# Two layers over a sparse 8192 x 8192 adjacency matrix: partial sums kept back in DRAM, one more pair of direct groups, and zeros found in halves

## The edit

- `DIRECT_GROUPS` of strip 3 goes from 4 to 6: two code groups fewer (80) and two direct groups more (50).
- In group 0, tiles 2 and 3 have whole relus; tile 3's ranks go to `part_ps` and wait for `part_ready`. `partial_copy` is in two halves around the second relu of tile 1.
- In groups whose tile 0 has half relus (direct ones and group 0), the zeros of the group two ahead are found in two halves: relu, half of the zeros, relu, other half.
- The direct sums of strips 1 to 6 no longer go into x1 by way of `end_own`. POOL stores `partial_t` in DRAM (`partials`), and loads the six back at the end of the first phase into room that is free by then. DVE adds them in `sums_out`, both chunks now being DVE's (ACT's part is gone). `end_own` is four plain transposes.
- `end_h1t`, `end_support`, `end_own` and the steps of ACT that belong to them are a group sooner. `x1_mix` is gone: `lin_x` adds `x_all` to the linear part in group 14 of the strip itself, and `x1_add` follows `x1_scale`; the DVE steps behind them are a group sooner.
- ACT waits for `biases_ready` 1 before the first counts, and for 2 before the loop.

```diff
-DIRECT_GROUPS = (0, 2, 4, 4, 6, 8, 10, 12)
+DIRECT_GROUPS = (0, 2, 4, 6, 6, 8, 10, 12)
@@ whole relus and banks
-    def whole_relu(n):
-        return n % groups > 0 and not is_direct(n)
+    def whole_relu(n, k):
+        return (n % groups > 0 or k >= 2) and not is_direct(n)
+    def bank_of(n, k):
+        return k % 2 if whole_relu(n, k) else 0
@@ gpsimd
                 pool.dma_start(adj_v[:], rows_t[s]).then_inc(adj_v_in, 16)
+                if s > 1:
+                    pool.wait_ge(part_ready, s - 1)
+                    pool.dma_start(partials[s - 1], partial_t[:]).then_inc(partial_out, 16)
...
+            pool.wait_ge(partial_out, 16 * (strips - 2))
...
+            pool.wait_ge(part_used, direct_total)
+            for s in range(1, strips - 1):
+                pool.dma_start(partial_rooms[s], partials[s]).then_inc(partial_in, 16)
             first_supports(strips - 1)
@@ tensor
-                if whole_relu(n) and k == 1 and n // groups > 1:
+                if n % groups == 0 and k == 3 and c == 0 and n // groups > 1:
                     pe.wait_ge(part_ready, n // groups - 1)
@@
             def end_own(e):
-                if e:
-                    pe.wait_ge(part_ready, e)
-                    for c in range(2):
-                        nc.tensor.matmul(e0_ps[halves[c], :], merge[:], partial_t[:, chunks[c]],
-                                         start=True, stop=True, skip_group_check=True)
-                for t in range(0, TILES, 2):
-                    both = t_a[:, t:t + 2, :].rearrange("p t f -> p (t f)")
-                    ins = nc.tensor.matmul(e0_ps[:, in_pair(t)], both, ident[:], start=e == 0, stop=True,
-                                           skip_group_check=True)
-                ins.then_inc(own_ps, 1)
-            end_at = {(0, 0): [end_agg], (8, 1): [end_h1t], (8, 3): [end_support], (9, 2): [end_own]}
+                transposes(t_a).then_inc(own_ps, 1)
+            end_at = {(0, 0): [end_agg], (7, 1): [end_h1t], (7, 3): [end_support], (8, 2): [end_own]}
@@ scalar
-            act.wait_ge(biases_ready, 2)
+            act.wait_ge(biases_ready, 1)
             fetch_before(0)
...
+            act.wait_ge(biases_ready, 2)
             for n in range(total):
...
                     relu(n, k, 0)
+                    if k == 0 and n + 2 < total and n and not whole_relu(n, 0):
+                        find_half(n + 2, 0)
+                    if g == 0 and k == 1 and s > 1:
+                        partial_copy(s - 1, 0)
                     relu(n, k, 1)
+                    if g == 0 and k == 1 and s > 1:
+                        partial_copy(s - 1, 1)
                     if k == 0 and n + 2 < total and n:
-                        find_zeros(n + 2)
+                        if whole_relu(n, 0):
+                            find_zeros(n + 2)
+                        else:
+                            find_half(n + 2, 1)
@@ vector
+            def lin_x(e):
+                dve.wait_ge(lin_done, e + 1)
+                if e:
+                    dve.wait_ge(lo_done, e)
+                step(nc.vector.tensor_tensor(t_b[:], e0_ps[:].rearrange("p (t f) -> p t f", f=F), x_all[:, own(e), :], ALU.add))
...
+                for c in range(2):
+                    sums = rank_ps[:, chunks[c]] if s % 2 == 0 else part_ps[:, chunks[c]]
+                    if s:
+                        ins = nc.vector.tensor_tensor(feat_o[c], sums, partial_rooms[s][:, chunks[c]], ALU.add)
```

101 lines of the change are left out of this document (59 added, 42 removed).

## The computation

```
layer 0:  deg = row sums of adj;  neigh = adj @ h / (deg + 1)
          x1  = x + [h, neigh] @ W.T                     (W is 64 x 128)
layer 1:  h1  = relu(layernorm(x1));  support = h1 @ weight
          mask = adj != 0;  rank = cumsum(mask, axis=1);  d = rank[:, -1:]
          k = min(d, 100);  pos = rank - (d - k)
          w = mask * (0.5 ** (k - pos) where pos > 0, else 0)
          out = x1 + w @ support + bias
```

## The kernel as it stood

| | |
|---|---|
| median of three runs | 1161.72 us (1159.3 to 1162.5) |
| the profiled execution | 1161.46 us, of which the span is 1159.7 us |
| PE busy | 1119.9 us, 97% |
| DVE busy | 985.0 us, 85% |
| ACT busy | 905.5 us, 78% |
| POOL busy | 60.2 us, 5% |
| the sixteen DMA engines | mean 313 GB/s over the span |
| granted TensorE clock | 0.998 of full speed |

### Profiler output for the unedited kernel

How to read it: one execution, slowest core, us unless ns; L and a number is a source line. 1 busy time by engine, 2 the same in 40 slices (tenths; PEclk the granted TensorE clock), 3 DMA queues, 4 the chain that set the end, 5 groups by cost and what they waited for, 6 DMA issues and landing times.

```text
span 1159.7 us, 18135 instructions
## 1 busy us (share of the span) xinstructions
PE 1119.9 (97%) x7101; PEld 466.9 (40%) x7101; DVE 985.0 (85%) x576; ACT 905.5 (78%) x1154; POOL 60.2 (5%) x84
## 2 busy tenths in 40 slices
PE   6899999999999999999999999999999999999998
PEld 2333433443334333433344344434443444444443
DVE  6899899989987998799878977897779868788775
ACT  3788688878887888788777877787878877796773
POOL 4000000100010001000000000000000000020000
PEclk9999999999999999999999999999999999999999
DMA  9899999989996999799877977797669762888871
GB/s 365 296 391 398 371 346 421 367 330 358 411 363 250 357 410 359 261 346 407 311 274 292 406 276 264 258 409 272 238 259 364 272 232 80 298 286 297 303 257 71
DMA packets 47523, 363.07 MB, mean 313 GB/s; under 512 B 7216, under 2 KB 8336, under 8 KB 31056
## 3 DMA queue, kind: packets, MB, share of 16 engines
q10 hardware_dynamic: 30384, 308.82, 69.4%
q1 hardware_dynamic: 14576, 49.03, 11.8%
q0 software_dynamic: 2480, 4.07, 1.1%
HBM read 315.72 MB, written 45.09 MB: 311 GB/s over the span
## 4 chain that ended last, share of the span: by engine, by line
PE 66%; DVE 17%; ACT 6%; DMA 4%; issue 4%; ACTq 1%; SPq 0%; DVEq 0%
PE l L459 23%; PE rank L443 11%; DVE deg_acc L1006 8%; PE tot L428 7%; DVE mask L992 6%; PE rank L655 6%; PE part L655 5%; PE part L486 5%; DMA mask<-before 3%; PE part L443 3%; ACT code L733 2%; ACT w_direct L728 2%; PE e L507 1%; PE e L532 1%; PE e L501 1%
## 5 line engine op out<-in xcount | busy, mean ns | idle before, releaser
L459 PE MATMUL l<-adj,h_all 128*64 128x512 f32 x2048 | 527.3, 595 | 11.5 <-DMA adj<-adj_t 10.2
L1006 DVE TENSOR_TENSOR deg_acc<-deg_acc,adj 128x4096 f32<-128x4096 f32 x117 | 517.0, 4419 | 0.0
L992 DVE TENSOR_SCALAR mask<-adj 128x3072 bf16<-128x3072 f32 x128 | 225.0, 1758 | 99.7 <-PE rank L443 85.4
L728 ACT ACTIVATE w_direct<-rank 128x512 int16<-128x512 f32 x276 | 160.3, 597 | 68.7 <-PE rank L443 64.7
L443 PE MATMUL rank<-mask,here 128*64 128x512 bf16 x944 | 182.4, 386 | 9.4 <-ACT w_direct L728 5.4
L733 ACT ACTIVATE code<-part 128x1024 uint8<-128x1024 f32 x148 | 151.2, 1021 | 37.5 <-PE part L443 36.9
L459 PEld LDWEIGHTS l<-adj,h_all 128*64 128x64 f32 x2048 | 145.1, 137 | 81.9 <-issue 20.6
L704 ACT ACTIVATE mask<-adj 128x1024 bf16<-128x1024 f32 x128 | 134.5, 1051 | 2.3 <-DMA adj<-adj_t 2.3
L733 ACT ACTIVATE code<-rank,rank_bias 128x1024 uint8<-128x1024 f32 (+1 forms) x90 | 93.2, 1038 | 40.4 <-PE rank L443 37.3
L443 PEld LDWEIGHTS rank<-mask,here 128*64 128x64 bf16 x944 | 52.8, 109 | 159.8 <-ACT code L733 58.6
L443 PE MATMUL part<-mask,here 128*64 128x512 bf16 x592 | 115.4, 385 | 0.6 <-ACT code L733 0.4
(11 more groups left out here) (159 smaller groups left out, 869.7 us busy)
## 6 DMA issues: line engine op xcount, KB each, us to landing
adj<-adj_t ACTq DMA_DIRECT2D x126, 2048.0 KB, 9.8
codes<-code ACTq DMA_DIRECT2D x82, 512.0 KB, 11.2
adj<-codes SPq DMA_DIRECT2D x45, 512.0 KB, 5.2
mask<-codes SPq DMA_DIRECT2D x18, 512.0 KB, 5.1
code<-codes SPq DMA_DIRECT2D x10, 512.0 KB, 5.0
deg_acc<-codes SPq DMA_DIRECT2D x9, 512.0 KB, 4.9
adj<-adj_t SPq DMA_DIRECT2D x2, 2048.0 KB, 11.4
mask<-before SPq DMA_DIRECT2D x256, 4.0 KB
```

The costliest lines, as they stand in the source:

```text
L459: ins = nc.tensor.matmul(l0_ps[halves[c], :], h_all[:, place(tau), :], adj[:, n % SLOTS, cols], start=tau == 0, stop=True, skip_group_chec ...
L728: nc.scalar.activation(w_direct[:, k % 2, cols].bitcast(I16), rank_ps[:, cols], ACT.Relu, bias=bias, scale=CODE_UNIT).then_inc(relu_done, 1)
L992: nc.vector.tensor_scalar(mask[:, n % RING, OWN_TILE + 1:, :].rearrange("p k i -> p (k i)"), adj[:, n % SLOTS, (OWN_TILE + 1) * STRIP:], 0 ...
L1006: nc.vector.tensor_tensor(deg_acc[:], deg_acc[:], adj[:, n % SLOTS, :], ALU.add).then_inc(deg_added, 1)
```

## On the chip

Change in run time: -1.4%.

The median after is 1144.98 us (1143.93 to 1146.74, four runs), against 1162.11 us for the kernel before on the same chip: a ratio of 0.986, with a 95% interval of 0.9837 to 0.9883. The kernel is 17.1 us faster; 19.6 us were forecast. The profiled execution took 1144.9 us, its span 1142.8 us, 16.9 us less than the span before.

What follows compares the result with a forecast made beforehand. DVE was taken to pace stored groups of strips with few direct ones, PE the direct groups, late strips and second phase. Terms -15.1 + 0.6 - 1.1 - 4.0 = -19.6 us gave 1141.9 from 1161.5; range 1136 to 1152 us.

Steps and rivals of the forecast that it cites:

- 1. `end_own`: End of a strip: four plain transposes take 1.37 us less in strips 2 to 7 and once in the second phase.
- 2. Zeros in halves: Direct groups: one half fills ACT's hole, next relu 0.33 us sooner; PE's 0.23 us loss goes, 0.33 of 0.71 at `support_hi`.
- 3. Group 0: Group 0 of a strip: waits for half relus go, 0.43 us where PE paces, 0.1 us where DVE does.
- The terms for strips 5 and 7: Strips 5 and 7, taken as paced by PE: -3.1 us and -3.6 us.
- 4. `x1_mix` and the earlier ends: One DVE step less saves 0.60 us net; strip 0 pays 0.6 us; `end_support` in group 7 moves PE work under DVE's pace.
- 5. Strips 1 and 6: Strip 1: -0.8 us (0 to -1.4), its last loads just in time. Strip 6: -3.4 us, taken as PE's.
- 6. The start: Before strip 0's first ranks: counts copied 3.6 us sooner, PE's wait goes, -1.1 us (0 to -3.6).
- 7. The second phase: Second phase: two code groups -3.5 us, `end_own` -0.9, third decode -0.25, last `sums_out` addition +0.6; sum -4.0 us.
- The loads of the partials: POOL's six loads, 3 MB, starting at about 991 us and first wanted at 1051.98: costed at nothing.
- Rival C: Second phase: partials land after 1049 us and `sums_out` waits; past 1069 the kernel is slower than before; 1163 us, chance 0.04.
- A: Stored groups of strips 5 to 7 go at DVE's pace too, which hides the rest; 1151.5 us, chance 0.13.
- D: DMA load or the moved ends bring an unseen wait of 1 us per strip; 1149 us, chance 0.08.

## Review

### Why the prediction was right, and where it was not

**What bounds the kernel.** That there are two bounds, DVE and PE, is right. That whole strips belong to one or the other was the step that failed. Adding to each engine alone showed both at work in strips 2 to 5, one after the other. That strips 2 and 4 came to -2.1 and -2.7 against -2.3 and -3.0 is in part luck: the forecast gave `end_own` nothing there, where its merges alone are worth 0.8 to 1.1 us, and let nearly all of DVE's idle time go but the wait at the start of the strip. Of DVE's 2.7 us of idle time in groups 0 to 10 of strip 2, 1.7 us are still there (65.90 - 64.22), while its busy time fell by 1.24 us and not by 0.60. In strip 5 the new wait for `t_c`, a loss of 0.75 us, is as much as the 0.7 us by which -2.4 misses -3.1. That the total is within 3 us of the forecast owes something to luck as well: strip 0 gave 3.2 us more than its term, no more than it varies by, and the clock in strip 1 took 1.7 back.

**1. `end_own`.** The size is right: the group that carries it takes 10.08 us before and 8.72 after in strips 6 and 7, from one copy of counts to the next, 1.36 us less, where 1.37 was forecast. Putting two merges back gives 0.86 us of that. The other 0.5 us fits the transposes, 1.09 us before and 0.59 after, and was not undone by itself. What failed is where it counts: it counts in strips 2 to 4 too. In the second phase (0.9 us forecast) the merges' share is worth nothing.

**2. Zeros in halves.** Right: 0.25 us to a plain direct group where 0.23 was forecast, an operation of 0.63 us where 0.62 was estimated. The part of it at `support_hi` came in strips 6 and 7 (0.55 us of wait before, 0.20 after). In strip 5 it came as well (0.98 us with whole zeros, 0.64 with halves), but the sooner ends had put 0.43 us on that wait.

**3. Group 0.** The wait went as forecast and the time did not: strips 2 to 5 are no longer without this edit, and strip 7, PE's own, keeps 0.26 us of 0.43. The terms for strips 5 and 7 were too high by that much.

**4. `x1_mix` and the earlier ends.** A DVE step costs its own length in strips 2 to 4 (0.7 us, against 0.60 forecast), and 1.3 us in strip 5, which the forecast had not given it. The earlier ends by themselves are worth nothing that shows. They are what allows strip 3 six direct groups, which is worth nothing either.

**5. Strips 1 and 6.** Strip 1 was forecast at -0.8 and is +1.3. The clock accounts for it. This is a stretch of the changed kernel, then one of the kernel before:

```profile
137.00:144.00 7.00, 7.00 (x27) 3.22 (x27) 3.07 (x4) 2.33 (x4) 0.00 (x0) 0.53 0.34 136
```

```profile
140.00:150.00 10.00, 10.00 (x60) 5.13 (x61) 6.05 (x4) 5.26 (x8) 0.00 (x0) 0.83 0.61 217
```

Granted clock is the third number from the end. PE's matmuls say the same: a set of neighbour sums takes 1.92 us at 1.2 GHz and 1.02 us at 2.4 GHz (timelines, after and before).

```profile
138.84 1.92 PE L483 MATMUL l<-adj,h_all 128*64 128x512 f32 x4
```

```profile
144.35 1.02 PE L459 MATMUL l<-adj,h_all 128*64 128x512 f32 x4
```

In both kernels the clock fell near the end of the degree matmuls, which have one column each, and then stood at 1.2 GHz for 3.4 us before and for 6.8 us after. The 3.4 us more of it make the group 1.7 us longer. It isn't tied to the change: of all fourteen traces five have 3.4 us and nine 6.8 us, both among kernels with the same strip 1. The four new kernels with 3.4 us have strips 1 of 114.0 to 115.1 us, those with 6.8 us 115.5 to 116.2. Against 114.3 before, at 3.4 us, that is -0.3 to +0.8; the forecast's -0.8 is not borne out, and only the best of the four lies within its 0 to -1.4.

Strip 6 was forecast at -3.4 and is -2.0. The timeline has a single mishap of about 0.9 us: ACT needed 2.13 us to issue one store, where most take 0.44 to 0.7 us, and PE waited for the relu behind it.

```profile
743.45 2.13 ACTq L768 DMA_DIRECT2D codes<-code  x1
...
746.70 0.41 PE L467 MATMUL part<-mask,here 128*64 128x512 bf16 x2 [0.36 <-ACT code L761]
```

In other runs with the same strip 6 it took as little as 124.4 us, -2.9. The remaining 0.5 us is not assigned.

**6. The start.** -1.1 forecast for the start, 1.2 shown at the first rank. The forecast put strip 0's length at +0.6 and -1.1; of the 3.7 us measured, the other 2.5 us are not settled as the edit's, since the same instructions gave ends 4.2 us apart. For the same reason no run can show the +0.6 us.

**7. The second phase.** -3.5 us for two groups is right (3.3), and the wait for ACT at its beginning stayed (1.58 to 1.64 us). The +0.6 us of the tail came as 0.5: from the start of the last `sums_out` to the start of the last addition it takes 2.45 us after and 1.95 before, as the second addition of DVE now stands in PE's way, with no code group left behind it. The term for `end_own` failed.

**The loads of the partials**, costed at nothing, cost nothing that shows. Timeline of POOL and of DVE's next decode, and the DMA issues (count, KB each, median us from issue to landing), changed kernel:

```profile
978.47 2.11 POOL L430 DMA_DIRECT2D h_all<-partials  x4 [49.98 <-PE part L510]
...
981.98 4.49 DVE L1125 TENSOR_SCALAR adj<-adj 128x4096 int16<-128x4096 uint8 x2
```

```profile
h_all<-partials POOLq DMA_DIRECT2D x4, 512.0 KB, 8.5
w_direct<-partials POOLq DMA_DIRECT2D x1, 512.0 KB, 16.5
```

POOL issues four in 2.11 us, 0.53 us each, and is through with all six by 981.62 us, just before that decode. The last landed near 998 us, over 35 us before it is wanted. Rival C needed 1069. So these loads don't show what DVE's decodes would do to them. Other issues of POOL do. This one began 0.4 us into a copy of DVE's and lasted 0.13 us beyond it; the second had no DVE instruction beside it:

```profile
134.01 2.28 DVE L1034 COPY deg_acc<-adj 128x4096 f32<-128x4096 f32 x1
134.40 2.02 POOL L416 DMA_DIRECT2D adj_v<-rows_t  x1 [42.77 <-DVE rank_v L1056]
...
1134.54 0.54 POOL L434 DMA_DIRECT2D out_t<-t_a  x1 [11.22 <-DVE t_a L1213]
```

The six output stores that POOL issues as a decode runs take 1.22 us each, and the four issues from 1000.10 on, beside decodes, 1.41 us each; beside additions of DVE's of 4.42 us (926.47 to 928.49) four issues took 0.5 us each. The Trainium skill, "SBUF — State Buffer", section "SBUF: two separate sides", by which POOL cannot write descriptors while DVE holds the shared port, spoke for rival C, and these rows agree with it. What failed in rival C is its size: at 1.41 us an issue, six would take 8.5 us in place of 3.2, an estimate from these rows, and would still be some 30 us ahead.

**Rivals A and D.** A, with DVE hiding the rest of strips 5 to 7, forecast an unchanged pace of direct groups there; they got 0.25 us shorter each. But part of A is true: the step added to DVE is felt in strip 5. D, an unseen wait per strip, is true in kind (`t_c`, 0.75 us of loss in strip 5) at less than its price, and hidden in the terms above.

### What to carry to other kernels

Ask which engine paces which part of a stage, not which paces the stage, and test it by adding one operation to each engine: a saving on an engine counts only in the part that this engine paces. Cutting an operation in two can pay although the halves are dearer together, if one half fits into a hole in front of the operation that is waited for. And look at the same stretch in several traces before crediting an edit with it: strip 0 moved by 5 us and strip 1, by its clock, by 1.7 us with no edit in them, as much as most terms of the sum.

### What was not expected of the hardware

The time of a few stretches differs between executions of the same instructions by more than the whole kernel's spread suggests: strip 0 by up to 5 us, in most traces along with waits for the small DMAs that bring one row of a mask each, beside full loads. The half clock at the start of strip 1 lasted 3.4 us in five traces and 6.8 us in nine, and in three kernels another 3.4 us of it fell into the end of strip 7 (1.8 us longer). The issue of a store on ACT's queue takes now and then 1.0 to 2.1 us instead of 0.44 to 0.7, mostly at other places in other traces. An issue on POOL's queue takes 0.54 us, but 1.22 to 2.02 us where it meets a decode or a copy of DVE's, and not where it meets DVE's additions. And loads behind one another on POOL's queue overlap: six of 512 KB issued within 3.2 us had all landed within 20 us of the first issue.
